# Softmax sums shared differently between VectorE and POOL, and a rewoven feed-forward part, in a transformer layer

## What was changed

In the first half (c = 0) VectorE adds tiles 2, 3 and 4 in four pieces of 256 columns per head; POOL adds tiles 0, 1, 5, 6, 7 and then VectorE's sum; TensorE makes four products with ones and not eight. The second half stays as it was. POOL's adds go one step later in its order. In the feed-forward part the groups are interleaved more deeply: VectorE gates two tiles of the next group before a group's scales and two after them, the down product runs three groups behind, the rounding constants move from VectorE to ScalarE as two activations, the exponent mask is a tensor_tensor against a broadcast constant, and the last group is rounded in two halves. Some operations of the norms and of the batch ends move by one step.

```diff
-FIRST_KEYS = 2
+VECTOR_TILES = ((2, 3, 4), (0, 1))
+POOL_LAG = 1
...
         def add_step(P, i):
             c, jt = i // JT, i % JT
-            if jt <= FIRST_KEYS:
+            if jt in VECTOR_TILES[c] or jt == pool_tiles(c)[0]:
                 return
...
+        def add_vector_sum(P):
+            pool.wait_ge(key_part, parts_summed(P, 1))
+            pool.wait_ge(key_sum, keys_added(P, 0, JT - 1))
+            nc.gpsimd.tensor_tensor(psum_keys[:, 0], psum_keys[:, 0], first_sum[:, 0], ALU.add).then_inc(whole_sum, 1)
...
+                if i == 9 and present(P):
+                    add_vector_sum(P)
                 if i == 9 and present(F):
                     normalise(F, 1)
...
-                if present(P):
-                    add_step(P, i)
+                owner, at = (P, i - POOL_LAG) if i >= POOL_LAG else (F, i - POOL_LAG + STEPS)
+                if present(owner):
+                    add_step(owner, at)
...
-        def first_keys(P, c, a):
-            dve.wait_ge(exp_done, STEPS * P + JT * c + FIRST_KEYS)
...
+        def three_tiles(P, q):
+            dve.wait_ge(exp_done, STEPS * P + VECTOR_TILES[0][-1] + 1)
+            if P > 0 and q == 0:
+                dve.wait_ge(whole_sum, P)
+            a, part = q // 2, bass.ts(q % 2, QUARTER)
+            tiles = probs[:, VECTOR_TILES[0][0]:VECTOR_TILES[0][-1] + 1, a, part]
+            nc.vector.tensor_reduce(first_sum[:, 0, a, part], tiles.rearrange("p r n -> p n r"), AX.X, ALU.add)\
+              .then_inc(key_part, 1)
...
                 for second in range(2):
+                    if present(P) and d == 4 and second:
+                        three_tiles(P, 2)
+                        three_tiles(P, 3)
                     N, u = maxima_at(P, d, second)
...
-                if present(P) and d in (1, 3, 5, 6):
-                    first_keys(P, d // HALF, int(d in (3, 6)))
+                if present(P):
+                    if d in (2, 3):
+                        three_tiles(P, d - 2)
+                    if d in (5, 6):
+                        two_tiles(P, d - 5)
...
         def softmax_sums(F, c):
             bank(("S", F, c))
-            pe.wait_ge(key_part, 2 * (2 * F + c) + 2)
-            pe.wait_ge(key_sum, keys_added(F, c + 1))
-            for part in (first_sum, psum_keys):
+            if c == 0:
+                pe.wait_ge(whole_sum, F + 1)
...
+            parts = (psum_keys,) if c == 0 else (first_sum, psum_keys)
+            for part in parts:
...
+        def constants_h(g, q):          # ScalarE
...
+            nc.scalar.activation(h_exp[q], h_exp[q], ACT.Relu, bias=rounding[:, 0:1]).then_inc(h_two_done, 1)
+            act.wait_ge(h_two_done, g + 1)
+            nc.scalar.activation(h_exp[q], h_exp[q], ACT.Identity, bias=rounding[:, 1:2], scale=ROUND_C)\
+              .then_inc(h_val_done, 1)
...
+        def values(g, q):               # VectorE
+            link(scaled(h_all[g % 4], h_all[g % 4], GT * FFN // BLOCK, h_recip))
+            wide = [PART, GT * FFN]
+            nc.vector.tensor_tensor(h_exp[q].bitcast(I32), h_all[g % 4].bitcast(I32),
+                                    h_mask.bitcast(I32).broadcast_to(wide), ALU.bitwise_and).then_inc(h_exp_done, 1)
...
+        def group(g, q):                # VectorE
+            if g < GROUPS - 1:
+                gated(g + 1, (0, 1))
+            if g == 1:
+                output_half(1)
+            if g > 2:
+                add_residual(g - 3)
+            scales(g, q)
+            if g < GROUPS - 1:
+                gated(g + 1, (2, 3))
+            if g == 0:
+                filled(dve, ("S", PAIRS - 1, 1))
+            values(g, q)
+            if g == GROUPS - 1:
+                own_rounding(g, q)
+                add_residual(g - 2)
...
+        def group(g, q):                # TensorE
             gate_and_up(g, (2, 3))
...
+            if g > 2:
+                down(g - 3, (0, 1))
...
             if g < GROUPS - 1:
                 gate_and_up(g + 1, (0, 1))
...
+            if g > 2:
+                down(g - 3, (2, 3))
```

More of the change, by code:

```diff
@@ L119, in block_program @@
     qscale = sb("qscale", [PART, 72])
+    rounding = sb("rounding", [PART, 2])
     wgT = sb("wgT", [PART, FFN])
@@ L136, in block_program @@
     y_val = [xnT[:, g * CH:(g + 1) * CH] for g in range(GROUPS)]
-    tanh_all = probs_flat[:, 0:GT * FFN]
-    h_all = [probs_flat[:, (1 + r) * GT * FFN:(2 + r) * GT * FFN] for r in range(3)]
-    hT = probs_flat[:, 4 * GT * FFN:4 * GT * FFN + GT * 3 * PART]
+    tanh_tiles = [probs_flat[:, i * FFN:(i + 1) * FFN] for i in range(2)]
+    h_all = [probs_flat[:, 2 * FFN + r * GT * FFN:2 * FFN + (r + 1) * GT * FFN] for r in range(4)]
+    hT = probs_flat[:, 2 * FFN + 4 * GT * FFN:2 * FFN + 4 * GT * FFN + GT * 3 * PART]
     h_exp = [t[:, :].rearrange("p c a n -> p (c a n)")[:, 0:GT * FFN] for t in (psum_keys, first_sum)]
@@ L147, in block_program @@
     halves = [st[0][:, c] for c in range(2)]
+    last_exp = st[1][:, :].rearrange("p c n -> p (c n)")[:, 0:2 * FFN]
     gate_up, hT_banks, down_banks = [mx, st[1]], [ms, halves[1]], [po, mx[:, 0], mx[:, 1]]
+    h_mask, h_round = (halves[0][:, 2 * PART + i:2 * PART + i + 1] for i in range(2))
     h_amax, h_recip = (halves[0][:, i * PART:i * PART + GT * FFN // BLOCK] for i in range(2))
@@ L163, in block_program @@
     rotated, hi_done, lo_done = sem("rotated"), sem("hi_done"), sem("lo_done")
-    mask_done, key_part = sem("mask_done"), sem("key_part")
+    mask_done, key_part, whole_sum = sem("mask_done"), sem("key_part"), sem("whole_sum")
     maxcol_done = sem("maxcol_done")
@@ L174, in block_program @@
     w_val_done, y_val_done, yq_done = sem("w_val_done"), sem("y_val_done"), sem("yq_done")
-    h_own_done = sem("h_own_done")
+    h_own_done, h_exp_done, h_two_done, rounding_done = (sem(n) for n in ("h_own_done", "h_exp_done", "h_two_done",
+                                                                         "rounding_done"))
     gu_ps, tanh_done, h_done = sem("gu_ps"), sem("tanh_done"), sem("h_done")
@@ L249, in read_out, with pool_tiles, keys_added, parts_summed @@
         engine.wait_ge(ms_free, order_of[unit] + 1)
-    def keys_added(P, c):
-        return (JT - FIRST_KEYS - 1) * (2 * P + c)
+    def pool_tiles(c):
+        return [jt for jt in range(JT) if jt not in VECTOR_TILES[c]]
+    def keys_added(P, c, jt=-1):
+        done = [sum(n <= jt for n in pool_tiles(c)) - 1 if jt >= 0 else 0]
+        return P * (2 * JT - 2 - sum(len(t) for t in VECTOR_TILES)) + c * (len(pool_tiles(0)) - 1) + max(done[0], 0)
+    def parts_summed(P, c):
+        return 6 * P + (0, 4, 6)[c]
     ATTENTION_ROWS = slice(TPB, TILES)
@@ L395, in add_step @@
             else:
-                pool.wait_ge(key_sum, keys_added(P, c) + jt - FIRST_KEYS - 1)
+                pool.wait_ge(key_sum, keys_added(P, c, jt) - 1)
                 first = psum_keys[:, c]
@@ L438, in round_h @@
             pool.wait_ge(h_val_done, g + 1)
-            round_and_scale(h_all[g % 3], h_exp[q], h_scale[:, q], GT * FFN // BLOCK).then_inc(hq_done, 1)
+            round_and_scale(h_all[g % 4], h_exp[q], h_scale[:, q], GT * FFN // BLOCK).then_inc(hq_done, 1)
         def variance(rows, statistics, root):
@@ L502, in ffn_norm @@
                 shift(batch_rows(b))
-            if (P % PPB, i) == (3, 11):
+            if (P % PPB, i) == (3, 13):
                 y_scales(2 * b)
@@ L654, in exp @@
                 old, c, jt = (step_n - RING) // STEPS, ((step_n - RING) // JT) % 2, (step_n - RING) % JT
-                if jt < FIRST_KEYS:
-                    act.wait_ge(key_part, 2 * (2 * old + c) + 2)
+                if jt in VECTOR_TILES[c]:
+                    act.wait_ge(key_part, parts_summed(old, c + 1))
                 else:
-                    act.wait_ge(key_sum, keys_added(old, c) + max(jt - FIRST_KEYS, 1))
+                    act.wait_ge(key_sum, keys_added(old, c, max(jt, pool_tiles(c)[1])))
             nc.scalar.activation(probs[:, step_n % RING], st[step_n % 2][:, :], ACT.Exp, scale=SCALE)\
@@ L714, in pair @@
                     hi(1, P + 1)
-                if d == 5 and present(L) and L != 1:
-                    hi(L, 0)
                 if d == 7 and present(L) and L != 1:
@@ L723, in pair @@
                         v_evac(X, u)
+                if d == 5 and present(L) and L != 1:
+                    hi(L, 0)
                 if (P, d) == (LAST_P, 0):
-                    act.wait_ge(pv_ps, STEPS * PAIRS - JT + FIRST_KEYS)
-                    act.wait_ge(key_part, 4 * PAIRS)
+                    act.wait_ge(pv_ps, STEPS * PAIRS - JT + len(VECTOR_TILES[1]))
+                    act.wait_ge(key_part, 6 * PAIRS)
                     gate_tanh(0, (0,))
@@ L742, in pair @@
                     normalise_x(P // PPB + 1, d // 2)
-                if P % PPB == 3 and PPB < P < PAIRS and d in (1, 2):
-                    normalise_y(2 * (P // PPB - 1) + d - 1)
+                if P % PPB == 3 and PPB < P < PAIRS and d in (2, 3):
```

(168 more changed lines are left out.)

2 lines of the change are left out of this document (1 added, 1 removed).

## The computation

```python
x = x + attention(layernorm(x), gamma, beta, w_qkv, w_out, b_out)
x = x + feed_forward(layernorm(x), w_gate, w_up, w_down)

# attention, per batch and head, after the rotary embedding of q and k
scores = einsum('bhid,bhjd->bhij', qr, kr) * 64 ** -0.5
probs = softmax(scores)
out = einsum('bhij,bhjd->bhid', probs, v)
...
# feed_forward
gate = fp4_linear(x, w_gate)
y = fp4_linear(x, w_up)
h = silu(gate) * y
return fp4_linear(h, w_down)

def fp4_quant_dequant(x):        # of both operands of fp4_linear, blocks of 16
    scale = maximum(max(abs(xb)) / 6.0, 1e-12)
    idx = searchsorted(_MID, abs(xb / scale))
    return _GRID[idx] * sign(xb) * scale
```

## The kernel as it stood

| | |
|---|---|
| time, median of 3 runs | 1540.29 us (1539.41 to 1540.51) |
| profiled execution, its own time | 1539.5 us |
| its span | 1537.7 us |
| mean granted TensorE clock | 0.983 |
| TensorE busy | 1458.0 us, 95% |
| VectorE busy | 1159.8 us, 75% |
| ScalarE busy | 896.4 us, 58% |
| POOL busy | 1346.2 us, 88% |
| POOL's add of one tile (128 x 1,024) | 2383 ns each |
| VectorE's sum of tiles 0 and 1, one of two pieces | 1242 ns each, 128 of them |

### Profiler output for the unedited kernel

How to read it: one execution, slowest core, us unless ns; L and a number is a source line. 1 busy time by engine, 2 the same in 40 slices (tenths; PEclk the granted TensorE clock), 3 DMA queues, 4 the chain that set the end, 5 groups by cost and what they waited for, 6 DMA issues and landing times.

```text
span 1537.7 us, 28203 instructions
## 1 busy us (share of the span) xinstructions
PE 1458.0 (95%) x10537; PEld 771.2 (50%) x10537; DVE 1159.8 (75%) x1566; ACT 896.4 (58%) x1384; POOL 1346.2 (88%) x789
## 2 busy tenths in 40 slices
PE   4799999999999999999999999999999999997677
PEld 2345555555555455555555455555555455553455
DVE  7887777777777777777778777777777778754786
ACT  1366666666666666766566666666666656663222
POOL 3599999889889899999889899999889899975774
PEclk9899999999999999999999999999999999999898
DMA  5211121112111121111211111122112111100001
GB/s 142 48 37 49 36 50 50 41 50 49 49 45 33 45 50 35 50 41 49 49 49 45 36 43 49 36 50 48 42 50 50 45 45 33 31 25 16 7 14 35
DMA packets 69207, 67.26 MB, mean 44 GB/s; under 512 B 26512, under 2 KB 52432, under 8 KB 69072
## 3 DMA queue, kind: packets, MB, share of 16 engines
q1 hardware_dynamic: 69072, 65.46, 17.0%
HBM read 29.25 MB, written 2.62 MB: 21 GB/s over the span
## 4 chain that ended last, share of the span: by engine, by line
PE 87%; DVE 8%; issue 2%; ACT 2%; POOL 1%; DMA 0%; SPq 0%; ACTq 0%; DVEq 0%; POOLq 0%
PE po L1169 28%; PE st L1156 24%; PE mx L1217 11%; PE ms L1197 8%; PE ms L1234 4%; PE ms L1182 4%; PE ms L1245 4%; PE ms L1225 1%; PE mx L1304 1%; PE st L1304 1%; DVE probs L848 1%; DVE negmax L893 1%; DVE st L842 1%; POOL psum_keys L398 1%; DVE probs L1061 1%
## 5 line engine op out<-in xcount | busy, mean ns | idle before, releaser
L398 POOL TENSOR_TENSOR psum_keys<-psum_keys,probs 128x1024 f32<-128x1024 f32 x256 | 610.0, 2383 | 72.8 <-ACT probs L659 50.6
L659 ACT ACTIVATE probs<-st 128x1024 f32<-128x1024 f32 x512 | 497.5, 1028 | 122.3 <-PE st L1156 117.9
L893 DVE TENSOR_REDUCE negmax<-mx 128x2 f32<-128x1024 f32 x322 | 393.4, 1222 | 121.3 <-PE mx L1217 121.0
L1169 PE MATMUL po<-probs,v 128*64 128x512 f32 x2048 | 483.5, 593 | 0.0
L895 DVE TENSOR_REDUCE negmax<-mx 128x1 f32<-128x512 f32 x186 | 128.6, 692 | 183.4 <-PE mx L1217 183.4
L1169 PEld LDWEIGHTS po<-probs,v 128*64 128x64 f32 x2048 | 141.7, 137 | 218.9 <-issue 164.3
L1217 PE MATMUL mx<-keys_hi,queries_hi 64*128 64x512 f32 x1016 | 231.6, 452 | 13.8 <-DVE negmax L893 6.9
L1156 PE MATMUL st<-queries_lo,keys_hi 64*128 64x512 f32 x1024 | 201.9, 391 | 0.0
L1156 PE MATMUL st<-queries_hi,keys_hi 64*128 64x512 f32 x1024 | 201.7, 390 | 0.0
L1156 PE MATMUL st<-queries_hi,keys_lo 64*128 64x512 f32 x1024 | 201.7, 391 | 0.0
L1217 PEld LDWEIGHTS mx<-keys_hi,queries_hi 64*128 64x128 f32 x1016 | 95.8, 185 | 167.1 <-issue 124.8
(11 more groups left out here) (173 smaller groups left out, 1770.2 us busy)
## 6 DMA issues: line engine op xcount, KB each, us to landing
kq<-sin_part SPq DMA_DIRECT2D x256, 128.0 KB, 2.4
rsum<-recips SPq DMA_DIRECT2D x128, 128.0 KB, 2.9
wqkv<-in_L_attn_w_qkv_dram SPq DMA_DIRECT2D x32, 192.0 KB, 2.8
resid<-in_L_attn_x_dram SPq DMA_DIRECT2D x4, 512.0 KB, 8.1
wout<-in_L_attn_w_out_dram SPq DMA_DIRECT2D x32, 64.0 KB, 2.6
out_dram<-resid SPq DMA_DIRECT2D x8, 256.0 KB, 2.3
sums<-sums_kept SPq DMA_DIRECT2D x64, 4.0 KB
spread<-sums SPq DMA_DIRECT2D x64, 4.0 KB, 1.5
```

The costliest lines, as they stand in the source:

```text
L398: nc.gpsimd.tensor_tensor(psum_keys[:, c], first, probs[:, (STEPS * P + i) % RING], ALU.add)\
L659: nc.scalar.activation(probs[:, step_n % RING], st[step_n % 2][:, :], ACT.Exp, scale=SCALE)\
L893: nc.vector.tensor_reduce(out, banks[:, :], AX.X, ALU.max, negate=True).then_inc(mx_free, 1)
L1169: last = mm(po[HD * a:HD * a + HD, :], v[:, P % 2, KEY_ORDER[jt], HD * a:HD * a + HD], probs[:, step_n % RING, a], start=(jt == 0), stop=( ...
```

## A guess before measuring

The prediction took TensorE to bound the attention pairs (busy 397.6 of 400 us). It summed 1540.3 - 14.7 (products) + 2 (waits) - 11 (feed-forward) = 1516.6 us, predicting 1517 us, range 1504 to 1531.

## Measured

Run time went down by 1.8%.

The changed kernel takes 1512.76 us (median of 4 runs, 1511.85 to 1513.24) against 1540.40 us before (4 runs): 27.6 us less, ratio 0.982 with a 95% interval of 0.980 to 0.984.

A forecast was written before the change was run, and what follows sets the result against it.

The forecast's parts named there:

- The products: 0.46 us in each of 32 pairs, 14.7 us: Attention pairs, first half: dropping four of eight products with ones shrinks a unit by 0.46 us, 14.7 us over 32 pairs.
- POOL's chain ends 0.6 us ahead of TensorE: Attention pairs, first half: rotation, two tile adds and VectorE's sum end near 761.7, TensorE's product at 762.29, 0.6 us slack.
- The rival: Attention pairs: VectorE's sum or POOL's chain comes 1.6 us late in every pair, costing 51 us, 1566 us; slower 0.05.
- I allow 2 us in all for waits from both: Attention pairs: new TensorE waits for VectorE and POOL cost 2 us in all, added to the time.
- the maximum behind the two pieces that were added: Attention pairs: two VectorE reductions precede a row maximum whose bank TensorE wants back about 1 us after its present read.
- The feed-forward part: 11 us: Feed-forward groups: weaving in the next group's gates, less what is taken back, saves 11 us.
- the 9 us to be taken back: Feed-forward part: longer mask operations, later first group and last batch's norm chain take back part of the 20 us.
- Five groups were to go from 15.9 to 11.8 us each: Feed-forward part: five groups' scales, 15.9 us each, come 11.8 us apart, which would save 20 us.
- "a little": End of the feed-forward part: rounding in halves shortens the end a little, with no size of its own.

## Looking back

### Why the prediction was right, and where it missed

The main cause of the 27.6 us: TensorE sets the pace of the attention pairs, and it lost four of eight products with ones in 32 pairs. With that alone (VectorE's part of the first half left out of the softmax sum, so that nothing else moved) the old kernel went from 1539.84 to 1526.19 us, 13.65 us. The rewoven feed-forward part alone was worth 11.3 us (1529.29 against 1540.59 us). A third part was not foreseen: short waits of TensorE that the new order took away, 3.4 us in a run of their own and 2.7 us by the trace.

**The products: 0.46 us in each of 32 pairs, 14.7 us.** Right in mechanism, 1 us too large; measured 0.43 us a pair and 13.65 us. The TensorE timeline shows why it is 0.43 us and not four durations: a product is two instructions of 376 to 404 ns, four products start within 0.03 us and run side by side, and the unit of eight was followed by the next work after about 1.0 us, that of four after 0.57 us.

**POOL's chain ends 0.6 us ahead of TensorE.** Right, with more slack than thought. From the start of the rotation to the end of VectorE's sum taken in, POOL needed 11.8 us (741.07 to 752.89), as estimated, and TensorE came 1.2 us later. In only two pairs did TensorE wait for this sum, 2.9 us in all and at most 1.7 us. The rival, a wait of about 1.6 us in every pair, would have given 1566 us; it is excluded.

**"I allow 2 us in all for waits from both."** This step, the cost of new waits of TensorE for POOL and VectorE, failed by its sign: the attention pairs gave 17.2 us by the traces and the products 13.65 us of them, so the balance of waits was a gain of about 4 us and not a cost of 2 us. New waits did come: TensorE waited 2.9 us for POOL's sum in two pairs, and 2.5 us for row maxima in seven places where it had waited 0.7 us in three. But more went away. The kernel before had a piece of VectorE's sum, 1.25 us long, ahead of a row maximum, and TensorE lost 0.15 us at that maximum's bank in 27 of 31 pairs; the new piece at this place is 1.03 us long, and the loss is gone. Moving the old piece away, and changing nothing else, made the kernel before 3.4 us faster (1539.84 to 1536.44 us). And TensorE lost 0.08 us ahead of the products with ones in 30 of 32 pairs, 2.7 us in all, until ScalarE had copied v out of their bank; the change puts that copy first, and it ends 1.0 us ahead. Three waits of 0.8 us for another copy of ScalarE (`max_copy`) went as well. That these two are worth their size is read from the traces; they were not run alone. The prediction looked only at the maximum behind the two pieces that were added, and that reading was right: it ends 0.28 us ahead of TensorE's need. It took the waits from the list of waits, which shows none under 0.15 us, and these were shorter.

**The gains do not simply add.** Putting the four products back in the changed kernel cost 8.7 us by the medians, not 13.65 us. In the profiled executions the half pairs with the products (stretches of 20.4 to 21.1 us between two transpositions of the row maxima) grew by 11.3 us and the others shrank by 1.6 us. With the products back, TensorE's listed waits in the attention pairs fell from 8.8 to 6.0 us, those for row maxima from 2.5 to 0.2 us. One such wait, in the changed kernel, by the timelines of POOL, VectorE and TensorE:

```profile
510.62 2.38 POOL L412 TENSOR_TENSOR psum_keys<-psum_keys,probs 128x1024 f32<-128x1024 f32 x1
...
510.77 2.26 DVE L1075 TENSOR_SCALAR ln_columns<-ln_columns 128x8 int32<-128x8 int32 x1
512.95 1.21 DVE L933 TENSOR_REDUCE negmax<-mx 128x2 f32<-128x1024 f32 x1
...
514.21 0.50 PE L1309 MATMUL mx<-keys_hi,queries_hi 64*128 64x512 f32 x2 [0.33 <-DVE negmax L933]
```

An operation on eight columns, 0.12 us in the kernel before, took 2.26 us and ended at 513.03 us, with POOL's add (513.00 us); the row maximum behind it came late, and TensorE waited. With the four products back the same operation took 0.56 us. All seven waits for row maxima in the changed kernel stand behind a VectorE operation that took 1.7 to 2.6 us beside POOL. That these operations make the difference is read from the traces; no kernel was run without them.

**The feed-forward part: 11 us.** The sum was right (10.5 us by the traces, 11.3 us alone), the terms less so, and that they met at 11 us is partly luck: the 9 us to be taken back were never split up. TensorE's waits for VectorE's gated tiles did shrink, as the mechanism says, from 28.1 us (nine waits) to 13.7 us (five). Five groups were to go from 15.9 to 11.8 us each and save 20 us; they went to 13.4 us and saved 12.5 us. The first two of them start 11.6 us apart, and the last three, where the norm of the last batch stands between them, 12.8 to 15.1 us. The two groups after them saved 2.5 us (23.7 to 21.1 us). The time from the start to the first scales grew from 7.9 to 9.9 us, as foreseen. The end was to get "a little" shorter by the rounding in halves; from the last scales to the end it grew from 22.9 to 25.4 us. The rows of POOL, VectorE and TensorE at the end of the changed kernel say why:

```profile
1492.18 2.59 POOL L434 TENSOR_TENSOR probs<-probs,h_scale 128x1408 f32<-128x1408 f32 x1
...
1493.94 0.89 DVE L897 TENSOR_TENSOR probs<-probs,st 128x704 f32<-128x704 f32 x1
...
1494.82 0.59 PE L1407 MATMUL ms<-ident,probs 128*128 128x128 f32 x3 [3.49 <-POOL probs L434]
...
1504.96 1.60 PE L1428 MATMUL mx<-wdT,probs 128*128 128x128 f32 x12 [0.31 <-ACT probs L782]
```

VectorE's first half of the last group was rounded at 1494.8 us, but TensorE had then just got the group before it, which POOL finished at the same moment, and both halves of that group's down product still stood ahead. TensorE began the last group at 1501.27 us; VectorE's second half was ready at 1498.41 us. So the halves brought nothing forward.

The constants' move to ScalarE and the new form of the mask are worth about 2.6 us of this together: with both undone the kernel took 1515.35 us and not 1512.76 us. The rest goes with the interleaved order, which was not split further.

### What to carry to other kernels

Where one engine is 99% busy, price a removed instruction by the distance to the next instruction's start, not by its own duration: 0.43 us here for four products, which are eight instructions of 0.38 us. Then look at what stands directly ahead of each operation that frees a bank of that engine, and compare its end with the start that waits for it, as waits under 0.15 us stand in no list; moving one such neighbour was worth 3.4 us over 32 pairs, and it cost no instruction. When an estimate rests on a new order of the last groups, ask which engine finishes the group before the last, since halving the last one does not help behind it.

### What the runs showed of the hardware

An elementwise operation of VectorE with one operand in the working memory and a constant ran at 0.89 us for 1,408 columns alone. Beside POOL it took up to 2.70 us (the mask) and 3.16 us (the constants); with the constants back on VectorE eight such operations were held up, and each ended 0.75 us after one of POOL's operations. Even one on eight columns (0.12 us) took 2.26 us, and it ended 0.03 us after POOL's add. The two-operand form with its second operand in a bank of partial sums took 1.62 us in all eight groups and was not held up, though POOL was busy beside most of them. It is slower alone. The run that undid it undid the move of the constants too, so what the form alone is worth in this kernel is not shown. The Trainium skill says of this, on the page "SBUF — State Buffer", section "Who interferes with whom", that VectorE in its two-port modes and GpSimd take a shared port pair for a whole instruction, and the one that comes second is blocked. The trace agrees: the held operations of 1,408 columns end a fixed 0.75 us after POOL's, and four of POOL's seven operations of the last kind (the one at 1428.16 us among them) took 3.11 to 3.12 us where the other three took 2.59 us, each of the four with VectorE's mask running at its start.
